# The last two batches of layer 0 in a program of their own, with banks and buffers of their own, and the waits before the experts' loads

## The chip, the cores and the metric

One core of one Trainium2 chip runs the kernel. The metric is the device time of one execution in microseconds (us), median of three runs. Times of instructions come from one profiled execution and count from the start of its span.

## The reference

Two layers over x of 8 batches x 256 rows x 256 columns, float32. Layer 0 is attention with 16 heads of 16 (a mask that shows each block of 64 rows itself and what is before it), then a mixture of experts: each row chooses 2 of 8 experts. Layer 1 is attention with 16 heads of 64 and a dense feed-forward with a low-rank part. What the change touches is the seam between layer 0's attention and its experts:

```
x = x + tanh(g_xattn[0]) * attention(layernorm(x), ctx)
n = layernorm(x);  xn = rms_norm(n, norm_scale)
scores = xn @ w_router.T;  top 2 of 8, softmax over the two
expert e: down_e( u * silu(gate) ),  u, gate = split(up_e(xn))
x = x + tanh(g_ffn[0]) * (sum over the two of weight * expert(xn) + n)
```

## The kernel before

The kernel has three parts, each a block in which every engine has its own program, and all engines meet at a barrier (L222 and L980 in the trace) between two parts. Engines order each other by semaphores, in an order written out by hand.

**Part A, attention of layer 0 and routing** (`phase_a`). It goes over batches b = 0 to 7 in slots p = 0 to 7, one pair of heads in each. Beside the heads of batch b run the end of batch b-1 ("post": inverse sums rT, their broadcast bc, the output projections wo0 and wo1, statistics) and the routing of batch b-2 ("tail": normalised rows xs, their transpose x2T, the router rt, first and second choice, rank within the expert, positions, scatter). Lists PE_A, ACT_A and DVE_A name which job stands in which slot. Batches 2 to 6 are one hardware loop; batch 7, and the rests of batches 6 and 7 (`batch(B, ...)` and `batch(B + 1, ...)`), follow unrolled.

Jobs take their turns in few PSUM banks: the projections, x2T and the value product in bank 6, rT, bc, wo0, wo1, rt and rank in bank 7. So each of these waits until the one before has been read out, also in the rest, where banks 0 to 5 are no longer used by heads. There is one buffer each of xp (the rows after attention), xs, their statistics and the positions pos4.

The routing writes to memory: GpSimd scatters each batch's rows of xs into `rows_in` with four indirect DMAs (L435), by positions that depend on the count of rows each expert had so far (`base`). The next batch's xs waits until the batch before has been scattered (L601), and GpSimd's root work for a batch (`post_root`) stands behind the scatter of the batch before it. GpSimd also adds the normalised rows to x (`post_skip`: two tensor_scalar and an addition).

When the counts are final, SP pads the end of each expert's rows with zeros: eight DMAs of 128 rows, each with a row number loaded from memory first (L344, L345), and waits for all of them (L346). GpSimd waits for all scatters (L470). DVE builds tables of which tile of 128 rows belongs to which expert (L754 to L787), and then moves the positions and forms the mixing weights (L790 to L806), for which ScalarE takes an exponential (L566). Then comes the barrier.

**Part B, the experts** (`experts_program`). 39 tiles of 128 rows. SP loads a tile of `rows_in` into xg (L1025), PE transposes it (L1110), multiplies it with w_up (L1118), ScalarE and DVE form the product, PE transposes and multiplies with w_dn (L1130).

**Part C, layer 1**, starts behind the barrier at the end of B.

Of the kernel before, what the change touches and what calls it, by code (L numbers as in the profile page):

```python
# [30 lines left out]
ACT = mybir.ActivationFunctionType  # L31
# [7 lines left out]
P = 128  # L39
# [4 lines left out]
NH = 16  # L44
# [122 lines left out]
def build(nc, x, ctxT, g_x, g_f, Wq0, bq0, Wk0, bk0, Wv0, bv0, Wo0, bo0, nscale, w_routerT, w_upT, w_downT,  # L167
          Wq1, Wkv1, Wo1, bo1, wiT, bi, woT, bo3, loraAT, loraB, gate_wT, gate_b, out):
    with ExitStack() as whole:
# [27 lines left out]
        scattered = sem("scattered")  # L197
# [16 lines left out]
def phase_a(nc, v):  # L214
# [7 lines left out]
    with ExitStack() as ctx:  # L222
# [52 lines left out]
        padi = sb("padi", [1, E], I32)  # L275

# [17 lines left out]
        hot_ready, pos_ready, padded = sem("hot_ready"), sem("pos_ready"), sem("padded")  # L294
# [7 lines left out]
        crow_ready, sel_done = sem("crow_ready"), sem("sel_done0")  # L302

        def keep_free(eng, b, p):
# [9 lines left out]
        def _(sp):  # L314
# [28 lines left out]
            for e in range(E):  # L343
                row = sp.value_load(padi[0:1, e:e + 1], min_val=0, max_val=PAD_ROW - P)  # L344
                sp.dma_start(rows_in[bass.ds(row, P), :], zrow[:]).then_inc(padded, 16)  # L345
            sp.wait_ge(padded, 16 * E)  # L346

        @block.gpsimd
        def _(pool):
# [58 lines left out]
            def post_root(b0):  # L408

                w = lnw2  # L410
                pool.wait_ge(stats2_ready, b0 + 1)
                if later(b0):
                    pool.wait_ge(xs_ready, b0)
                step.hold()
                step.done(pool.tensor_scalar(w[:, 0, :], mv2[:, :, 1], 1.0 + RMS_EPS, RMS_EPS * LN_EPS, ALU.mult, ALU.add))
                pool.tensor_tensor(w[:, 1, :], w[:, 0, :], nhalf[:], ALU.pow).then_inc(root2_ready, 1)
                step.done(pool.tensor_scalar(w[:, 2, :], mv2[:, :, 1], LN_EPS, None, ALU.add))
# [13 lines left out]
            def scatter(b0):  # L431
                pool.wait_ge(pos_ready, b0 + 1)
                step.hold()
                for j in range(2 * TT):
                    pool.indirect_dma_start(rows_in, bass.IndirectOffsetOnAxis(ap=pos4[:, j:j + 1], axis=0),  # L435
                                            xs[:, j % TT, :], None).then_inc(scattered, 16)
# [31 lines left out]
            batch(B, True, True, False)  # L468
            batch(B + 1, True, False, False)
            pool.wait_ge(scattered, 16 * (2 * NT + 1))  # L470

        @block.scalar
        def _(act):
# [10 lines left out]
            def consume(f, job, bt):  # L484

                r = f.bank(job)
# [75 lines left out]
            batch(B, True, True, False, heads=False)  # L562
            batch(B + 1, True, False, False, heads=False)
# [5 lines left out]
        def _(dve):  # L569
# [28 lines left out]
            def expert_rows(b0):  # L598

                dve.wait_ge(root2_ready, b0 + 1)  # L600
                dve.wait_ge(scattered, b0 * (32 * TT) + 16)  # L601
                for t in range(TT):
                    ins = dve.tensor_scalar(xs[:, t, :], xp[:, t, :], mv2[:, t, 0:1], lnw2[:, 1, t:t + 1],
                                            ALU.subtract, ALU.mult)
# [18 lines left out]
            def consume(f, job, bt):  # L623
                r = f.bank(job)
# [9 lines left out]
                if job in ("wo0", "wo1"):  # L634
                    t = int(job[2])
                    dve.wait_ge(x_shifted, bt + 1)
                    dve.wait_ge(xp_used, bt + 1)
                    dve.scalar_tensor_tensor(out=xp[:, t, :], in0=r[:, 0:D], scalar=gates[:, 0:1], in1=tile_of(bt)(t),
                                             op0=ALU.mult, op1=ALU.add).then_inc(f.taken_of(job), 1)
                    f.wait_taken(dve, job, bt)  # L640
                    step.done(dve.bn_stats(st2[:, t, :], xp[:, t, :]))
                    step.hold()
                    ins = dve.bn_aggr(mv2[:, t, :], st2[:, t, :])
# [16 lines left out]
            def ranks(bt):  # L660

                f, job = fam["route"], "rank"
                r = f.bank(job)
# [6 lines left out]
            def positions(bt):  # L670
# [7 lines left out]
                dve.wait_ge(scattered, bt * (32 * TT) + 16)  # L678
                dve.tensor_copy(pos_all[:, :, bass.ds(bt * TT, TT)], posf[:])
                dve.tensor_copy(pos4[:], posf[:].rearrange("p c t -> p (c t)")).then_inc(pos_ready, 1)  # L680
# [69 lines left out]
            batch(B, True, True, False, heads=False)  # L750
            batch(B + 1, True, False, False, heads=False)

# [36 lines left out]

            move = small[:, 40:48]  # L790
            moved = tab2[:, 0:2 * NT * E].rearrange("p (i e) -> p i e", e=E)
            all_rows = pos_all[:].rearrange("p c t -> p (c t)")
            dve.tensor_copy(moved[:, :, E - 1], all_rows)
            step.done(dve.tensor_scalar(move, tiles, float(P), float(CAP), ALU.mult, ALU.subtract))
            for e in range(1, E):
                ins = dve.tensor_scalar(moved[:, :, e - 1], moved[:, :, E - 1], float(CAP * e), move[:, e - 1:e],
                                        ALU.is_ge, ALU.mult)
            step.done(ins)
            step.done(dve.tensor_reduce(small[:, 112:144], moved, AX.X, ALU.add))
            step.done(dve.tensor_copy(all_rows, small[:, 112:144]))  # L800

            dve.wait_ge(mixes_done, 2)
            step.done(dve.tensor_scalar(mix[:, 0, :], gap[:], 1.0, None, ALU.add))
            step.done(dve.reciprocal(mix[:, 0, :], mix[:, 0, :]))
            step.done(dve.tensor_scalar(mix[:, 0, :], mix[:, 0, :], gates[:, 2:3], None, ALU.mult))
            step.done(dve.tensor_tensor(mix[:, 1, :], mix[:, 0, :], gap[:], ALU.mult))  # L806

        @block.tensor
        def _(pe):
            mm = pe.matmul  # L810

            def fill(f, job, bt):

                r = f.bank(job)
                f.wait_free(pe, job, bt)
# [25 lines left out]
                if job == "bc":  # L841
                    if later(bt):
# [3 lines left out]
                if job in ("wo0", "wo1"):  # L846
                    t = int(job[2])
                    if t == 0 and later(bt):
# [3 lines left out]
                if job == "x2T":  # L852
                    pe.wait_ge(xs_ready, bt + 1)
                    if not isinstance(bt, int) or bt + 2 < B:
                        fam["proj"].wait_taken(pe, "qk1", bt + 2)
                    else:
                        pe.wait_ge(out_taken, B * 2 - 1 + bt + 2 - B)
                    for c in range(DC):
                        for t in range(TT):
                            o = c * S + t * P  # L860
                            ins = pe.transpose(r[:, o:o + P], xs[:, t, c * P:c * P + P], ident[:])
                if job == "rt":
                    fam["turn2"].wait_taken(pe, "x2T", bt)
                    if not isinstance(bt, int) or bt + 1 < B:
                        fam["post"].wait_taken(pe, "rT", bt + 1)
                    else:
                        fam["post"].wait_taken(pe, "wo1", bt)
# [4 lines left out]
                if job == "rank":  # L872
                    pe.wait_ge(hot_ready, bt + 1)
                    if not isinstance(bt, int) or bt + 1 < B:
# [94 lines left out]
            batch(B, True, True, False, heads=False)  # L969
            batch(B + 1, True, False, False, heads=False)  # L970
# [13 lines left out]
def experts_program(nc, v, ctx):  # L984

    bank, ident, ns, row_tab, exp_tab = (v[k] for k in ("bank", "ident", "ns", "row_tab", "exp_tab"))
    w_up, w_dn, rows_in, rows_out = (v[k] for k in ("w_up", "w_dn", "rows_in", "rows_out"))
    sb = lambda name, shape, dt=F32: ctx.enter_context(nc.sbuf_tensor(name, shape, dt))
# [33 lines left out]
    def _(sp):  # L1022
# [3 lines left out]

        load(0, 0, 0)
# [60 lines left out]
    def _(dve):  # L1088
        def gated(i, u):
            dve.wait_ge(silu_ready, i + 1 + 2)  # L1090
            dve.tensor_tensor(hh[:, u, :], U_BANK[u][:], sg[:, u, :], ALU.mult).then_inc(h_ready, 1)  # L1091

# [822 lines left out]
```

## Time and profile before

| | us |
|---|---|
| median of 3 runs | 1174.2 (1173.53 to 1175.45) |
| the profiled execution | 1175.77 |
| its span, first to last instruction | 1173.9 |
| PE busy | 1050.2 (89%) |
| DVE busy | 678.2 (58%) |
| ScalarE busy | 494.6 (42%) |
| GpSimd busy | 196.5 (17%) |
| mean granted clock of TensorE | 0.958 |

A busy share is a mean over the three parts. In the timelines below a row gives the start, the length from the first to the last of its instructions, the engine, the line and the operation, with what it writes and reads, and in brackets the idle time before it with what ended it. PE is the tensor engine, DVE the vector engine, ACT ScalarE, POOL GpSimd; "q" behind an engine is its sequencer.

### The profile page before, as it was taken

Reading aid. Unit: us, or ns where it says so; the run is one execution under the profiler, and the core shown is the slowest. Engines: PE = TensorE matmul, PEld = TensorE weight load, DVE = VectorE, ACT = ScalarE, POOL = GpSimd, SP = SyncE. Lnnn points to the kernel's source line nnn. Section 1 sums busy time; section 2 is a strip of 40 time slices with the busy share of each in tenths; the row PEclk is TensorE's granted clock in tenths of the full one; section 3 lists DMA queues with packets and bytes.
Section 4 is the critical chain, followed back from the end, with each engine's and each line's share of the span. In section 5 each row is a group of like instructions: output and inputs, shape, how many; then the busy total and the mean of one; then the engine's idle time right before and its main releaser. Section 6 shows DMA issues by size and latency. Waiting matters only on the chain. (4 is left out here: it accounts for less than half of the span.)

```text
span 1173.9 us, 23583 instructions
## 1 busy us (share of the span) xinstructions
PE 1050.2 (89%) x7574; PEld 787.2 (67%) x7575; DVE 678.2 (58%) x1584; ACT 494.6 (42%) x1649; POOL 196.5 (17%) x252
## 2 busy tenths in 40 slices
PE   3699999972899999992899999999999999999987
PEld 2466666651566666662677788787887878878765
DVE  2356777764122222225667786777867778676653
ACT  1477878850222222223553543434434344343312
POOL 4114455534000000006311000011000110000000
PEclk9799999995899999995999999999999999999998
DMA  8700000002311111116000000001000010000000
GB/s 276 289 11 28 27 27 27 27 19 74 116 45 47 47 45 45 45 36 224 1 29 1 28 1 12 25 0 36 0 10 26 0 36 0 9 1 1 10 9 10
DMA packets 38770, 49.84 MB, mean 42 GB/s; under 512 B 6432, under 2 KB 33440, under 8 KB 38720
## 3 DMA queue, kind: packets, MB, share of 16 engines
q1 hardware_dynamic: 34352, 40.28, 10.3%
q0 software_dynamic: 3120, 8.52, 2.2%
q8 instruction: 29, 0.48, 0.2%
q10 hardware_dynamic: 1248, 0.40, 0.1%
q14 instruction: 21, 0.17, 0.0%
HBM read 36.60 MB, written 12.58 MB: 42 GB/s over the span
## 5 line engine op out<-in xcount | busy, mean ns | idle before, releaser
L1438 ACT ACTIVATE prob<-heads_bank,nmax 128x256 f32<-128x256 f32 x256 | 119.6, 476 | 142.5 <-DVE nmax L1682 142.5
L1118 PE MATMUL heads_bank<-w_up,xgT 128*128 x236 | 110.5, 605 | 0.8 <-ACT xgT L1064 0.8
L1091 DVE TENSOR_TENSOR hh<-heads_bank,sg 128x512 f32<-128x512 f32 x39 | 27.0, 692 | 140.8 <-ACT sg L1070 140.8
L523 ACT ACTIVATE prob<-heads_bank,nmax 128x128 f32<-128x128 f32 (+1 forms) x256 | 104.8, 436 | 4.1 <-DVE nmax L716 3.2
L1688 DVE COPY wv<-heads_bank 128x512 f32<-128x512 f32 x128 | 87.6, 684 | 9.5 <-PE heads_bank L1827 8.4
L1682 DVE TENSOR_REDUCE nmax<-heads_bank 128x2 f32<-128x512 f32 x128 | 82.0, 682 | 18.1 <-PE heads_bank L1838 16.5
L1827 PE MATMUL heads_bank<-ident,prob 128*128 128x128 f32 x512 | 84.1, 287 | 3.2 <-DVE wv L1688 3.1
L1827 PEld LDWEIGHTS heads_bank<-ident,prob 128*128 128x128 f32 x512 | 53.8, 141 | 36.8 <-issue 20.0
L1118 PEld LDWEIGHTS heads_bank<-w_up,xgT 128*128 128x128 f32 x236 | 44.3, 195 | 49.7 <-issue 49.7
L1130 PE MATMUL bank<-w_dn,hT 128*128 x312 | 73.9, 380 | 0.9 <-DVE hT L1098 0.9
L1851 PE MATMUL heads_bank<-wv,V 128*64 128x256 f32 x512 | 69.4, 392 | 0.0
L1413 ACT ACTIVATE pre<-pre 128x256 f32<-128x256 f32 x64 | 26.7, 418 | 96.6 <-DVEq L1638 96.6
L1301 POOL TENSOR_SCALAR lnw<-mv 128x2 f32<-128x2 f32 x16 | 3.5, 222 | 377.1 <-DVE mv L1480 220.6
L919 PE MATMUL heads_bank<-kT,qz 32*64 32x64 f32 (+3 forms) x1024 | 58.7, 318 | 7.5 <-ACT prob L523 6.0
L1593 DVE TENSOR_TENSOR qk_lo<-bank,qk_hi 128x512 fp32r<-128x512 f32 x64 | 44.2, 691 | 30.5 <-ACT qk_hi L1396 29.3
L1130 PEld LDWEIGHTS bank<-w_dn,hT 128*128 128x128 f32 x312 | 56.3, 190 | 7.6 <-issue 1.6
L1809 PE MATMUL bank<-wd,hT 128*128 128x256 f32 x256 | 59.1, 385 | 2.4 <-DVE hT L1572 2.4
L715 DVE TENSOR_REDUCE nmax<-heads_bank 128x2 f32<-128x256 f32 x64 | 26.7, 418 | 55.2 <-PE heads_bank L919 52.2
L1784 PE MATMUL bank<-wo,wk 128*128 128x256 f32 x256 | 58.0, 379 | 0.6 <-DVE xp L1612 0.6
L523 ACT ACTIVATION_READ_ACCUMULATOR prob<-heads_bank,nmax 128x1 f32 x256 | 56.9, 222 | 0.0
L1809 PEld LDWEIGHTS bank<-wd,hT 128*128 128x128 f32 x256 | 48.5, 194 | 9.0 <-issue 2.8
L1784 PEld LDWEIGHTS bank<-wo,wk 128*128 128x128 f32 x256 | 47.5, 190 | 6.9 <-DVE xp L1612 1.0
(299 smaller groups left out, 2689.7 us busy)
## 6 DMA issues: line engine op xcount, KB each, us to landing
w_up<-w_upT SPq DMA_DIRECT2D x8, 1024.0 KB, 14.1
xg<-rows_in SPq DMA_DIRECT2D x39, 128.0 KB, 2.0
rows_out<-yy SPq DMA_DIRECT2D x39, 128.0 KB, 1.7
w_dn<-w_downT SPq DMA_DIRECT2D x8, 512.0 KB, 12.2
cT<-ctxT SPq DMA_DIRECT2D x8, 256.0 KB, 2.8
cT_raw<-ctxT SPq DMA_DIRECT2D x8, 256.0 KB, 2.7
out<-ob SPq DMA_DIRECT2D x8, 256.0 KB, 2.2
x_all<-x SPq DMA_DIRECT2D x1, 1792.0 KB, 10.7
```

The costliest lines, as they stand in the source:

```text
L523: return act.activation(prob[:, 2 * (p % 2) + i, c0:c1], S_BANK[2 * (p % 2) + i][:, c0:c1], ACT.Exp, bias=nmax[:, p % 2, t, i:i + 1], accu ...
L919: ins = mm(S_BANK[j][CHUNK * n:CHUNK * n + CHUNK, o0:o0 + seen], qz[rows, c, a, q0:q0 + CHUNK], kT[rows, c, 0:seen], start=True, stop=True)
L1118: ins = pe.matmul(o[:], xgT[:, u, c * P:c * P + P], w_up[:, bass.ds(e * (DC * 2 * HID) + (c * 2 * HID + half * HID), HID)], start=c == 0, ...
L1130: ins = pe.matmul(Y_BANK[:, 0:D], hT[:, u, c * P:c * P + P], w_dn[:, bass.ds(e * (HC * D) + c * D, D)], start=c == 0, stop=c == HC - 1)
L1438: ins = act.activation(prob[:, s % 4, t * S:t * S + S], S_BANK[s % 2][:, t * S:t * S + S], ACT.Exp, bias=nmax[:, s % 4, t:t + 1], accum_ou ...
L1593: dve.tensor_tensor(qk[1][:, p % 2, :], r[:], qk[0][:, p % 2, :].bitcast(F32), ALU.subtract).then_inc(taken, 1)
L1682: dve.tensor_reduce(nmax[:, (s + h) % 4, :], S_BANK[h][:].rearrange("p (t k) -> p t k", t=TT), AX.X, ALU.max, negate=True).then_inc(nmax_r ...
L1688: dve.tensor_copy(pT[:, (s - 2) % NPT1, :], T_BANK[:]).then_inc(pT_taken, 1)
L1784: ins = mm(r[:, 0:D], oTn[:, g, t * P:t * P + P], wo[:, g, :], start=g == 0, stop=g == NP1 - 1)
L1809: ins = mm(r[:, 0:D], hT[:, c, t * P:t * P + P], wd[:, c, :], start=c == 0, stop=c == FC - 1)
L1827: ins = pe.transpose(o[:, kt * S + t * P:kt * S + t * P + P], p[:, t * S + kt * P:t * S + kt * P + P], ident[:])
L1851: ins = mm(O_BANK[HD1 * j:HD1 * j + HD1, 0:S], V[:, g // 2 % 2, kt, g % 2 * P + HD1 * j:g % 2 * P + HD1 * j + HD1], pT[:, (2 * g + j) % NP ...
```

## The change

The two unrolled rests are replaced, on every engine, by a program of their own. In it the jobs go to banks that heads no longer use: x2T to bank 0, rt of batch 6 to bank 1, wo0 and wo1 to banks 2 and 3, rank of batch 6 to bank 4, rt of batch 7 to bank 5, rank of batch 7 to bank 1. The last batch gets its own xp and xs (laid over the probabilities and the queries, which are dead by then), statistics, root work and positions. DVE does the second choice, ranks and positions of batch 6 after both projections of batch 7. GpSimd does the root work of batch 7 before the scatter of batch 6. Batch 7's skip goes to ScalarE as x * scale + bias.

ScalarE takes four of the eight paddings, after the counts. No engine waits in part A for scatters or paddings to land; SP waits for them at the start of part B, before its first load. The moving of positions and the mixing weights go to DVE's program of part B.

```diff
@@ phase_a
+        xp_last = prob[:].rearrange("p g k -> p (g k)")[:, 0:TT * D].rearrange("p (t d) -> p t d", t=TT)
+        xs_last = qz[:].rearrange("p c a s -> p (c a s)")[:, 0:TT * D].rearrange("p (t d) -> p t d", t=TT)
...
+        def pad(eng, experts):
+            for e in experts:
+                row = eng.value_load(padi[0:1, e:e + 1], min_val=0, max_val=PAD_ROW - P)
+                eng.dma_start(rows_in[bass.ds(row, P), :], zrow[:]).then_inc(padded, 16)
@@ sync
-            for e in range(E):
-                row = sp.value_load(padi[0:1, e:e + 1], min_val=0, max_val=PAD_ROW - P)
-                sp.dma_start(rows_in[bass.ds(row, P), :], zrow[:]).then_inc(padded, 16)
-            sp.wait_ge(padded, 16 * E)
+            pad(sp, range(0, E // 2))
@@ gpsimd
+            def last_skip():
+                w = lnw2_last
+                pool.tensor_scalar(w[:, 5, :], w[:, 4, :], 1.0, None, ALU.add)
+                step.done(pool.tensor_tensor(w[:, 6, :], w[:, 4, :], mv2_last[:, :, 0], ALU.mult))
+                pool.tensor_scalar(w[:, 6, :], w[:, 6, :], -1.0, None, ALU.mult).then_inc(skip_ready, 1)
...
-            batch(B, True, True, False)
-            batch(B + 1, True, False, False)
-            pool.wait_ge(scattered, 16 * (2 * NT + 1))
+            post_skip(B - 2)
+            post_root(B - 1)
+            last_skip()
+            scatter(B - 2)
+            scatter(B - 1)
@@ scalar
+            act.wait_ge(pT_ready, N * 2 - 1)
+            act.copy(pT[:, 2 * KEPT_AT[NPAIR - 1], :], T_BANK[0][:, 0:384]).then_inc(pT_first, 1)
+            consume(fam["turn2"], "x2T", B - 2, S_BANK[0])
+            act.wait_ge(out_ready, B * 2)
+            fam["post"].wait_taken(act, "bc", B - 2)
+            act.copy(oT[:, 1, :], O_BANK[:, 0:S]).then_inc(out_taken, 1)
+            consume(fam["turn2"], "x2T", B - 1, S_BANK[0])
+            act.wait_ge(skip_ready, 1)
+            for t in range(TT):
+                act.activation(x_all[:, (B - 1) * TT + t, :], xp_last[:, t, :], ACT.Identity,
+                               bias=lnw2_last[:, 6, t:t + 1], scale=lnw2_last[:, 5, t:t + 1])
+            act.wait_ge(tables_done, 2)
+            act.wait_ge(pads_done, 1)
+            pad(act, range(E // 2, E))
@@ vector
                 dve.wait_ge(root2_ready, b0 + 1)
-                dve.wait_ge(scattered, b0 * (32 * TT) + 16)
+                if not last(b0):
+                    dve.wait_ge(scattered, b0 * (32 * TT) + 16)
...
+            dve.wait_ge(probs_ready, B * NH)
+            invert(1)
+            for k in (NPAIR - 2, NPAIR - 1):
+                keep_free(dve, B - 1, k + 1) if k < NPAIR - 1 else keep_free(dve, B, 0)
+                dve.wait_ge(pT_ready, N * 2 + 2 * (k + 1 - NPAIR))
+                dve.tensor_copy(pT[:, 2 * KEPT_AT[k] + 1, :], T_BANK[1][:, 0:384]).then_inc(pT_last, 1)
+            expert_rows(B - 2)
+            consume(fam["post"], "rT", B - 1)
+            consume(fam["post"], "bc", B - 1)
+            consume(fam["route"], "rt", B - 2, S_BANK[1])
+            for t in range(TT):
+                consume(fam["post"], f"wo{t}", B - 1, S_BANK[2 + t])
+            second_choice(B - 2)
+            expert_rows(B - 1)
+            ranks(B - 2, T_BANK[0])
+            positions(B - 2)
+            consume(fam["route"], "rt", B - 1, T_BANK[1])
+            second_choice(B - 1)
+            ranks(B - 1, S_BANK[1])
+            positions(B - 1)
@@ tensor
+            turn(B, 0)
+            turn(B, 1)
+            fill(fam["turn2"], "x2T", B - 2, S_BANK[0])
+            fill(fam["post"], "rT", B - 1)
+            values(1, B - 1, False, False, False)
+            fill(fam["post"], "bc", B - 1)
+            fill(fam["route"], "rt", B - 2, S_BANK[1])
+            for t in range(TT):
+                fill(fam["post"], f"wo{t}", B - 1, S_BANK[2 + t])
+            fill(fam["route"], "rank", B - 2, T_BANK[0])
+            fill(fam["turn2"], "x2T", B - 1, S_BANK[0])
+            fill(fam["route"], "rt", B - 1, T_BANK[1])
+            fill(fam["route"], "rank", B - 1, S_BANK[1])
@@ experts_program, sync
+        sp.wait_ge(v["scattered"], 16 * (2 * NT + 1))
+        sp.wait_ge(v["padded"], 16 * E)
         load(0, 0, 0)
         load(1, 1, 0)
@@ experts_program, vector: what stood at L790 to L806 in part A, word for word, ahead of gated(0, 0)
```

## Rows read from the trace of the kernel before

**Rows 1.** The page's part 4: the chain that ended last, share of the span by engine.

```profile
PE 38%; DVE 5%; ACT 2%; issue 1%; ACTq 0%; DVEq 0%
```

**Rows 2.** Timeline of PE: start us, us, engine, line, op, [idle before <-releaser].

```profile
294.62 0.66 PE L1110 MATMUL heads_bank<-ident,xg 128*128 128x128 f32 x2 [16.01 <-DMA xg<-rows_in]
```

**Rows 3.** Instructions of line L222, the barrier: durations ns, then start us.

```profile
L222 POOLq DRAIN  x1: 2772/2772/2772, 287.1 to 287.1; - x1
...
L222 SPq DRAIN  x1: 7/7/7, 291.4 to 291.4; - x1
```

**Rows 4.** Timeline of SP (its DMA issues), 236:300.

```profile
280.79 9.05 SPq L345 DMA_DIRECT2D rows_in<-zrow  x8
```

**Rows 5.** DMA issues of 230:305: count, KB each, median us to landing.

```profile
rows_in<-zrow SPq DMA_DIRECT2D x8, 128.0 KB, 1.7
```

**Rows 6.** Timeline of DVE, 236:300.

```profile
250.91 0.47 DVE L638 SCALAR_TENSOR_TENSOR xp<-bank,gates,x_all 128x256 f32<-128x256 f32 x1
...
251.99 0.18 DVE L643 BATCH_NORM_AGGREGATE mv<-st 128x2 f32<-128x6 f32 x1
...
254.24 0.49 DVE L722 COPY pT<-bank 128x384 f32<-128x384 f32 x1
...
259.95 0.69 DVE L632 TENSOR_TENSOR oTn<-oT,bank 128x512 f32<-128x512 f32 x1
...
270.74 0.73 DVE L603 TENSOR_SCALAR xs<-xp,mv,lnw 128x256 f32<-128x256 f32 x2 [1.84 <-DMA rows_in<-xs,pos]
...
275.52 0.17 DVE L647 COPY lg<-bank 128x16 f32<-128x16 f32 x1 [4.05 <-PE bank L870]
...
276.77 0.17 DVE L654 SCALAR_TENSOR_TENSOR rw<-oh,lg 128x16 f32<-128x16 f32 x1
...
278.11 0.15 DVE L658 TENSOR_TENSOR gap<-r 128x2 f32<-128x2 f32 x1
...
279.58 0.16 DVE L680 CAST pos<-posf 128x4 uint32<-128x4 f32 x1
...
285.60 0.17 DVE L787 CAST exp_tab<-small 1x40 int32<-1x40 f32 x1
...
288.62 0.17 DVE L806 TENSOR_TENSOR mix<-mix,gap 128x16 f32<-128x16 f32 x1
```

**Rows 7.** Timeline of PE, the tail of batches 6 and 7.

```profile
254.27 0.63 PE L861 MATMUL bank<-ident,xs 128*128 128x128 f32 x4 [0.56 <-issue]
...
254.82 0.61 PE L840 MATMUL bank<-ident,rinv 128*16 128x128 f32 x4
...
255.91 1.51 PE L943 MATMUL bank<-pT,V 128*32 128x256 f32 x32 [0.48 <-ACT x2T L492]
...
257.35 1.06 PE L870 MATMUL bank<-wr,x2T 128*128 128x8 f32 x8
...
258.77 0.47 PE L845 MATMUL bank<-rT,sel 128*128 128x256 f32 x2 [0.36 <-DVE lg L647]
...
271.58 1.09 PE L861 MATMUL bank<-ident,xs 128*128 128x128 f32 x4 [3.98 <-issue]
...
273.64 1.84 PE L870 MATMUL bank<-wr,x2T 128*128 128x8 f32 x8 [0.97 <-issue]
```

**Rows 8.** Busy time by stretch; the granted clock (PEclk) is third from the right.

```profile
260.00:264.00 4.00, 1.38 (x8) 1.17 (x9) 2.83 (x17) 0.00 (x0) 0.00 (x0) 0.58 0.00 0
```

**Rows 9.** Timeline of POOL, 236:300.

```profile
252.67 0.72 POOL L416 TENSOR_TENSOR lnw<-lnw,nhalf 128x2 f32<-128x2 f32 x1
...
254.95 0.30 POOL L420 TENSOR_SCALAR lnw<-lnw,gates 128x2 f32<-128x2 f32 x1 [0.21 <-POOLq L163]
...
280.57 1.11 POOL L435 DMA_INDIRECT rows_in<-xs,pos  x1 [4.54 <-DVE pos L680]
...
284.52 0.96 POOL L435 DMA_INDIRECT rows_in<-xs,pos  x1 [0.30 <-issue]
```

**Rows 10.** Instructions of line L479: durations ns.

```profile
L479 ACTq DMA_DIRECT2D wo<-Wo x1: 981/981/981, 2.7 to 2.7; - x1
```

More of the change, by code:

```diff
@@ L302, in phase_a, with last, of @@
         crow_ready, sel_done = sem("crow_ready"), sem("sel_done0")
+        skip_ready = sem("skip_ready0")
+        def last(b):
+            return isinstance(b, int) and b == B - 1
+        def of(b, mine, final):
+            return final if last(b) else mine
         def keep_free(eng, b, p):
@@ L787, in _ @@
             dve.tensor_copy(exp_tab[:], nxt[0:1, :]).then_inc(mixes_done, 1)
[L790 to L806, printed above, removed]
         @block.tensor
@@ L810, in _, with fill @@
             mm = pe.matmul
-            def fill(f, job, bt):
-                r = f.bank(job)
-                f.wait_free(pe, job, bt)
+            def fill(f, job, bt, r=None):
+                own = r is None
+                if own:
+                    r = f.bank(job)
+                    f.wait_free(pe, job, bt)
                 if job == "xT":
@@ L841, in fill @@
                 if job == "bc":
-                    if later(bt):
+                    if later(bt) and not last(bt):
                         fam["route"].wait_taken(pe, "rt", bt - 1)
@@ L847, in fill @@
                     t = int(job[2])
-                    if t == 0 and later(bt):
+                    if t == 0 and not own:
+                        f.wait_taken(pe, "bc", bt)
+                    elif t == 0 and later(bt):
                         fam["route"].wait_taken(pe, "rank", bt - 1)
@@ L852, in fill @@
                 if job == "x2T":
+                    rows = of(bt, xs, xs_last)
                     pe.wait_ge(xs_ready, bt + 1)
-                    if not isinstance(bt, int) or bt + 2 < B:
+                    if own:
                         fam["proj"].wait_taken(pe, "qk1", bt + 2)
-                    else:
-                        pe.wait_ge(out_taken, B * 2 - 1 + bt + 2 - B)
                     for c in range(DC):
@@ L860, in fill @@
                             o = c * S + t * P
[L861 removed]
+                            ins = pe.transpose(r[:, o:o + P], rows[:, t, c * P:c * P + P], ident[:])
                 if job == "rt":
                     fam["turn2"].wait_taken(pe, "x2T", bt)
[L864 removed]
+                    if own:
                         fam["post"].wait_taken(pe, "rT", bt + 1)
[L866 to L867 removed]
                     for t in range(TT):
@@ L873, in fill @@
                     pe.wait_ge(hot_ready, bt + 1)
-                    if not isinstance(bt, int) or bt + 1 < B:
+                    if own:
                         fam["post"].wait_taken(pe, "bc", bt + 1)
@@ L987, in experts_program @@
     w_up, w_dn, rows_in, rows_out = (v[k] for k in ("w_up", "w_dn", "rows_in", "rows_out"))
+    tab2, small, pos_all, mix, gap, gates = (v[k] for k in ("tab2", "small", "pos_all", "mix", "gap", "gates"))
     sb = lambda name, shape, dt=F32: ctx.enter_context(nc.sbuf_tensor(name, shape, dt))
@@ L1091, in gated @@
             dve.tensor_tensor(hh[:, u, :], U_BANK[u][:], sg[:, u, :], ALU.mult).then_inc(h_ready, 1)
+        step = Steps(dve, sem("vec_step_b"))
+        tiles_of = small[:, 48:56]
+        move = small[:, 40:48]
+        moved = tab2[:, 0:2 * NT * E].rearrange("p (i e) -> p i e", e=E)
+        all_rows = pos_all[:].rearrange("p c t -> p (c t)")
+        dve.tensor_copy(moved[:, :, E - 1], all_rows)
+        step.done(dve.tensor_scalar(move, tiles_of, float(P), float(CAP), ALU.mult, ALU.subtract))
+        for e in range(1, E):
+            ins = dve.tensor_scalar(moved[:, :, e - 1], moved[:, :, E - 1], float(CAP * e), move[:, e - 1:e],
+                                    ALU.is_ge, ALU.mult)
+        step.done(ins)
+        step.done(dve.tensor_reduce(small[:, 112:144], moved, AX.X, ALU.add))
+        step.done(dve.tensor_copy(all_rows, small[:, 112:144]))
+        dve.wait_ge(v["mixes_done"], 2)
+        step.done(dve.tensor_scalar(mix[:, 0, :], gap[:], 1.0, None, ALU.add))
+        step.done(dve.reciprocal(mix[:, 0, :], mix[:, 0, :]))
+        step.done(dve.tensor_scalar(mix[:, 0, :], mix[:, 0, :], gates[:, 2:3], None, ALU.mult))
+        step.done(dve.tensor_tensor(mix[:, 1, :], mix[:, 0, :], gap[:], ALU.mult))
         gated(0, 0)
```

59 lines of the change are left out of this document (32 added, 27 removed).

## The prediction

> **What bounds the kernel now.** I read the page's chain first, then the waits of the tensor engine, then the two barriers, then the timelines of each engine between 250 and 296 us. The chain that ended last [rows 1] is tensor-engine work and does not reach back into layer 0 at all, so what the change can give is decided by one number: when the first transpose of the experts starts. It starts at 294.62 after 16.01 us of idle, released by the load of xg [rows 2]. From there the experts and layer 1 follow with the tensor engine dense, so a shift of that start should pass to the end one to one.
>
> What holds that start is the block barrier. The reader is to see that SP's drain, at 291.4, comes last, and that GpSimd's drain alone takes 2.77 us and ends at 287.1 + 2.77 = 289.9 [rows 3]. SP is last because it issues eight paddings one by one: 9.05 us from 280.79, so (9.05 - 0.33) / 7 = 1.25 us apart (I take 0.33 for the last issue), and then waits for the last to land, 1.7 us after its issue at 289.5 [rows 4, 5]. Those paddings wait for batch 7's counts, whose positions end at 279.58 + 0.16 = 279.74 [rows 6]. Behind that lies batch 7's own routing: its normalised rows started at 270.74 and waited for a scatter to land (the row names the DMA), then 8.3 us of transpose, router, two choices, rank and positions, one engine at a time, with the tensor engine at half clock [rows 6 to 8].
>
> **The end of batch 7's routing.** I rebuild the new order from the same operations.
>
> Up to the last turn nothing moves. Then DVE does reciprocal, last copy of pT and batch 6's rows in another order, with the rows now last. The group ended at 254.24 + 0.49 = 254.73 [rows 6]; with 0.2 for the bank the rows end at 254.9, about 0.8 later than before. PE: transposes of batch 6's rows and rT took from 254.27 to 254.82 + 0.61, so 1.16: 256.1 [rows 7]. The value matmuls 1.51: 257.6; before they had to wait for ScalarE to empty the output bank, which now isn't shared. bc 0.5: 258.1 (ScalarE's copy of the head output and DVE's two parts of rT lie beside these). In the old order bc had to wait for batch 6's logits to be taken from the same bank and came at 258.77; that wait goes. The product oTn 0.69 + 0.05: 258.85 (before: 260.64). PE does batch 6's router beside it, 1.06, and is done at 259.15; then both output projections back to back, each four matmuls of the width of bc's two, so an estimate of 0.95 each from bc's row, ready at 260.1 and 261.1.
>
> DVE now carries it. Logits and first choice, 276.77 - 275.52 = 1.25, from 259.2: 260.45. Twice residual, statistics and mean, each from 250.91 to 251.99 + 0.18, so 1.26: 262.97. Second choice of batch 6, 276.77 to 278.11 + 0.15, so 1.49: 264.46. GpSimd's root for batch 7 comes 252.67 + 0.72 - 252.17 = 1.22 after the statistics [rows 9], at 264.19, and is hidden behind the second choice. The rows of batch 7, 0.73, into a buffer of their own: **265.2, against 271.47**. The wait for the scatter's landing (1.84 in the row) goes; what is late next is DVE itself, by 0.3 only, then the root. From here I keep the old interval to the positions, 279.74 - 271.47 = 8.27, half clock included: **273.5**. That is 6.2 us earlier.
>
> Batch 6 pays for it: its ranks and positions now stand behind both projections and batch 7's rows. Rank, ranks and positions take at most 279.74 - 278.26 = 1.5, so they end by 266.7, well later than before. Who waits for that is GpSimd's queue. GpSimd does the root work of batch 7 first, done 254.95 + 0.30 - 252.17 = 3.08 after the statistics, at 266.05, then three small operations of the skip (about 0.35 each, a little over the 0.30 of the last row's operation, with a step wait: 1.0) to 267.1, at most 0.83 of start, then four scatters. Four scatters take from 280.57 to 284.52 + 0.96, so 4.91: they end by 272.8, 0.7 before batch 7's positions. So they are off the path, but with little room.
>
> **Scatter, drain, barrier.** First scatter of batch 7 at 273.5 + (280.57 - 279.74 = 0.83), end after 4.91: 279.2. Before, GpSimd then waited for the landing and drained from 287.1. That wait moves to SP's load queue. The drain isn't removed: 2.77 from about 279.25 ends at 282.0. I have no row of a drain straight after a scatter; its bounds are nothing (all that the drain waited for was over) and 2.77 after the landing, which came 287.1 - 285.48 = 1.6 after the last scatter. I take 2.77 from the end of the last scatter, since it is the row of the same engine and place.
>
> The others at the barrier: DVE's tables take 285.60 + 0.17 - 279.74 = 6.03, so 279.5. The rest of DVE's work, to 288.62 + 0.17, about 3.1 us, moves behind the barrier. It costs nothing there: DVE's first product waits for the up-projection, which begins only after the xg load. Without the move DVE would arrive at 282.6 and be the last, by 0.5. SP's four paddings are issued by 273.5 + 1.05 + 3 x 1.25 + 0.33 = 278.6 and land at 280.0.
>
> ScalarE has new work: two activations of 128x256 for the skip of batch 7 (in place of three wide operations of GpSimd), which wait for 267.1 and end near 268, before the counts exist; then four paddings, then the exponential of the gaps, which is queued behind them, and DVE's mix behind that, with nothing on the path. A padding from ScalarE with a row register isn't in the trace. Its nearest rows are SP's 1.25 and a plain issue on ScalarE of 0.98 [rows 10]; I take 1.25 and bounds of 1.0 and 2.0. They land at 273.5 + 1.4 + 3c + 1.7, which is 280.35 for 1.25 and 282.6 for 2.0. So c has to pass 1.8 before SP waits for them behind the barrier.
>
> After the barrier the same steps follow: from SP's drain at 291.4 to the first transpose 3.2 us, and 0.1 for two more waits of SP, ahead of the first load. 282.0 + 3.3 = 285.3 to 285.4, against 294.62: **9.2 us less**. Of these, 6.2 come from batch 7's chain and 3.0 from SP's paddings and waits leaving the barrier.
>
> The profiled execution took 1175.77 with a span of 1173.9; it would take 1166.6. It lies 1.6 over the median of the runs, 1174.2, so the median comes to **1165.0**. The semaphores, the three small buffers and the unrolled code of the last two batches I cost at nothing; the old tail was unrolled as well.
>
> **A rule that speaks against it.** Eight paddings from one queue were 1.25 apart, while each landed 1.7 after its issue; so they overlapped, and what counted was the issue [rows 4, 5]. The Trainium skill, DMA: Bandwidth & Descriptors, section Issuing engines are not separate DMA queues, says that DMAs started on several engines share the same 16 DMA engines, and that starting them from more engines saves only the sequencer's time, which it calls usually small beside the DMA. The row and this "usually" differ: here the sequencer's time is nearly all of it.
>
> **Rivals.**
> 1. The tensor engine keeps its full clock up to batch 7's router. Before, the mean granted clock was 0.58 in 260 to 264 [rows 8], after a stretch in which it sat idle; in the new order it is dense to 261.1. The transposes would take 0.63 instead of 1.09 and the router 1.06 instead of 1.84: 1.24 more, 10.4 in all, 1163.8. Against it: it idles again from 261.1 to about 264.4.
> 2. The drain counts from the landing: 1.6 later, 7.6 in all, 1166.6. For it: the only row stands behind such a wait.
> 3. The paddings become the last to land, as if splitting them saved nothing: they took 11.5 us from the positions to the landing (291.2 against 279.74), so 273.5 + 11.5 = 285.0, and SP loads then, behind an open barrier; gain 6.2, 1168.0. Against it: the 1.25 between issues.
> 4. The change doesn't do what it says: batch 7's chain isn't shortened (the half clock hits the projections too, or the routing waits on something that I don't see), and only the barrier's part is left, 3.1: 1171.1. Half of that lost too would be no change.
> 5. Slower: ScalarE's paddings. If one costs c there, the first transpose passes 294.62 once 276.6 + 3c passes 291.5, so from c = 5.0 on; at 6 the kernel takes 3 us more, 1177. Only a register load or an issue five times SP's would do it; the plain issue of 0.98 speaks against it.
>
> **How the numbers follow.** Forecast 0.54; rival 1 0.13; rival 2 0.12; rival 3 0.09; rival 4 0.08, of which 0.03 ends within the noise; slower 0.04. A measurement tells 0.2%, 2.3 us. So faster 0.93, same 0.03, slower 0.04. The lower end: no drain, so that SP waits only for the landing at 279.2 + 1.6 = 280.8, 1.3 more, and rival 1's 1.24 with a few tenths: 1162.2. The upper end: rival 3 with ScalarE at its upper bound or the projections at half clock (0.8): 1168.8. The likeliest case's own range is 1164 to 1166.3.
>
> **What would show it.** Right: the first transpose at 285.4 give or take 0.7; batch 7's rows on DVE ending near 265.2 without a wait for a DMA; positions of batch 7 near 273.5; the last arrival at the barrier GpSimd's drain, at 282.0, no longer SP; SP's first load released by the barrier and not by a landing; four paddings of ScalarE 1.25 apart; experts and layer 1 of equal length as before. Wrong: a gap on GpSimd of under 0.8 between the two groups of scatters (then the queue of eight is the path); the first load waiting for a landing; a matmul of batch 7's routing at another clock than I assumed; or a first transpose at 285 with an end that has moved by less.

## The result, and the profile after

The changed kernel takes 1166.3 us in the median of four runs (1164.75 to 1168.23), the kernel before 1174.0: ratio 0.9933, interval 0.9921 to 0.9946, 7.8 us less. In two later jobs the same kernel had medians of 1164.1 and 1164.8 against 1174.2 and 1174.3 (0.9918 both times, 0.9904 to 0.9932 and 0.990 to 0.9936), so 9.5 to 10.1 us less. The forecast was 1165.0.

The profiled execution took 1168.23 with a span of 1166.4. First the timeline of the tensor engine after the change, around the seam. The rows with `ident,prob` are the last turn, the six transposes of the last pair's probabilities; `pT,V` are the value matmuls.

```profile
253.92 0.42 PE L949 MATMUL bank<-ident,prob 128*128 128x128 f32 x1
...
255.71 1.12 PE L909 MATMUL heads_bank<-ident,xs 128*128 128x128 f32 x4 [1.37 <-DVE xs L646]
...
257.58 2.68 PE L989 MATMUL bank<-pT,V 128*32 128x256 f32 x29
...
267.35 1.11 PE L909 MATMUL heads_bank<-ident,qz 128*128 128x128 f32 x4 [0.44 <-DVE qz L646]
...
269.39 1.88 PE L916 MATMUL bank<-wr,x2T 128*128 128x8 f32 x8 [0.93 <-ACT x2T L519]
...
287.54 0.66 PE L1190 MATMUL heads_bank<-ident,xg 128*128 128x128 f32 x2 [13.22 <-DMA xg<-rows_in]
289.01 6.25 PE L1198 MATMUL heads_bank<-w_up,xgT 128*128 x8 [0.82 <-ACT xgT L1124]
```

The first transpose of the experts is at 287.54, against 294.62 [rows 2]. The clock is at half already within the last turn, whose last four transposes take 0.42 each where they took 0.27 before, and it stays there through the values: these matmuls, 1.51 before [rows 7], take 2.68 and a little more (29 of the 32 are in the row; all together 3.10). The busy times by stretch show where the clock fell and rose. A row gives the stretch, its length, the busy time of PE, PE's weight loads, DVE, ACT and POOL with their instructions, and then the granted clock, third from the right:

```profile
252.00:253.00 1.00, 0.00 (x0) 0.02 (x1) 0.65 (x4) 0.87 (x4) 0.36 (x2) 1.00 0.00 0
253.00:254.00 1.00, 0.99 (x6) 0.93 (x6) 0.20 (x1) 0.21 (x1) 0.83 (x3) 0.61 0.00 0
254.00:256.00 2.00, 0.63 (x4) 0.29 (x3) 1.21 (x3) 0.27 (x1) 1.57 (x3) 0.50 0.00 0
256.00:258.00 2.00, 2.00 (x15) 1.28 (x17) 0.17 (x1) 0.84 (x2) 1.97 (x2) 0.50 0.00 0
258.00:260.00 2.00, 2.00 (x29) 1.15 (x21) 0.66 (x2) 0.00 (x0) 1.27 (x1) 0.50 0.03 8
260.00:262.00 2.00, 1.93 (x14) 1.61 (x13) 1.09 (x4) 0.37 (x1) 0.00 (x0) 0.99 0.00 0
```

The timeline of DVE after the change answers rows 6:

```profile
254.92 0.73 DVE L646 TENSOR_SCALAR xs<-xp,mv,lnw 128x256 f32<-128x256 f32 x2
...
260.83 0.69 DVE L675 TENSOR_TENSOR oTn<-oT,bank 128x512 f32<-128x512 f32 x1 [2.14 <-ACT oT L596]
...
266.56 0.73 DVE L646 TENSOR_SCALAR qz<-prob,mv_last,lnw_last 128x256 f32<-128x256 f32 x2
...
271.30 0.17 DVE L692 COPY lg<-bank 128x16 f32<-128x16 f32 x1 [3.00 <-PE bank L916]
...
275.29 0.16 DVE L726 CAST pos_last<-posf 128x4 uint32<-128x4 f32 x1
...
281.13 0.17 DVE L851 CAST exp_tab<-small 1x40 int32<-1x40 f32 x1
...
287.32 0.18 DVE L1171 TENSOR_TENSOR mix<-mix,gap 128x16 f32<-128x16 f32 x1
```

Batch 7's rows (into the region of qz) start at 266.56 with no wait for a DMA; before, they started at 270.74 behind a scatter. Its positions end at 275.45 instead of 279.74. The mixing weights end at 287.50, behind the barrier, with nobody waiting. GpSimd's timeline, and then the instructions of the barrier (durations ns, then start us):

```profile
276.26 0.96 POOL L453 DMA_INDIRECT rows_in<-qz,pos_last  x1 [1.98 <-DVE pos_last L726]
...
280.05 0.96 POOL L453 DMA_INDIRECT rows_in<-qz,pos_last  x1 [0.30 <-issue]
```

```profile
L222 POOLq DRAIN  x1: 6627/6627/6627, 277.5 to 277.5; - x1
L222 SPq DRAIN  x1: 123/123/123, 280.5 to 280.5; - x1
L222 DVEq DRAIN  x1: 299/299/299, 281.0 to 281.0; - x1
L222 ACTq DRAIN  x1: 244/244/244, 281.3 to 281.3; - x1
```

GpSimd's drain now ends last, at 277.456 + 6.627 = 284.08: its sequencer is at it while the scatters still run, so what is to be read is its end, 3.07 after the end of the last scatter at 281.01. SP, last before [rows 3], is there at 280.6. Four paddings each on the timelines of SP and ScalarE, 1.2 to 1.3 us apart, took [rows 4]'s 9.05 down to:

```profile
276.50 3.94 SPq L328 DMA_DIRECT2D rows_in<-zrow  x4
```

```profile
276.74 4.12 ACTq L328 DMA_DIRECT2D rows_in<-zrow  x4
```

### The profile page after: what moved, and what is told of

Same layout as the page of the kernel before. It is cut to its first block and busy times, and to the rows that moved or that the text cites. A ratio compares the mean times of both kernels' runs of the same rounds, so it can differ in the third digit from the quotient of the medians.

```text
span 1166.4 us, 23575 instructions
## 1 busy us (share of the span) xinstructions
PE 1048.4 (90%) x7574; PEld 786.5 (67%) x7575; DVE 677.9 (58%) x1584; ACT 496.6 (43%) x1651; POOL 193.1 (17%) x252
## 5 line engine op out<-in xcount | busy, mean ns | idle before, releaser
L1889 PE MATMUL bank<-wd,hT 128*128 128x256 f32 x256 | 59.3, 386 | 2.4 <-DVE hT L1652 2.4
```

The source lines that it names most:

```text
L1889: ins = mm(r[:, 0:D], hT[:, c, t * P:t * P + P], wd[:, c, :], start=c == 0, stop=c == FC - 1)
```

## The experiments

An execution as a whole is a poor measure here: in 14 profiled executions the last turn of layer 0 ended anywhere from 250.9 to 254.5, the work up to it being untouched, but for eight idle transposes in three kernels below. So I cut every profile at four marks: the last turn's end, the end of batch 7's positions, the experts' first transpose, their last w_dn matmul. The clock column is when the granted clock first fell to half, counted from the last turn's end. The turn itself lies outside these stretches: it took 0.84 to 0.85 in thirteen executions and 1.33 in the first profile of the changed kernel, where the clock fell within it.

| kernel, execution | turn to positions | positions to transpose | sum | experts | clock falls | median us |
|---|---|---|---|---|---|---|
| before | 26.04 | 14.88 | 40.92 | 233.75 | 6.9 | 1174.0 |
| before_again | 26.03 | 14.90 | 40.93 | 233.72 | 6.9 | 1173.8 |
| after | 21.11 | 12.09 | 33.20 | 233.67 | -1.1 | 1166.3 |
| after_again | 19.05 | 12.03 | 31.08 | 233.60 | 10.3 | 1164.1 |
| after_third | 20.69 | 12.09 | 32.78 | 233.50 | 1.5 | 1164.8 |
| seam_only | 26.04 | 12.77 | 38.81 | 233.18 | 6.9 | 1171.0 |
| chain_only | 23.34 | 14.71 | 38.06 | 233.68 | 0.5 | 1167.7 |
| pool_wait | 20.44 | 13.96 | 34.39 | 234.07 | 0.9 | 1166.9 |
| sp_pads | 20.67 | 14.42 | 35.09 | 233.97 | 1.4 | 1167.6 |
| tables_in_a | 19.05 | 12.64 | 31.69 | 233.40 | 10.6 | 1165.1 |
| warm_tail | 17.86 | 12.26 | 30.12 | 232.52 | 14.0 | 1163.0 |
| warm_seam | 20.68 | 12.23 | 32.90 | 230.91 | 1.6 | 1164.3 |
| warm_both | 17.86 | 13.85 | 31.71 | 230.85 | 13.4 | 1163.6 |
| warm_both_again | 18.61 | 14.29 | 32.90 | 230.88 | 11.7 | 1162.5 |

**The kernels as they are.** No edit.

> The kernel before, unchanged, for a second profile. The last turn of layer 0 has ended between 250.9 and 254.5 us in the executions so far, though the code up to it does the same in all of them. Theory A (the front of the kernel varies by itself): it ends anywhere from 250 to 255 here too, and the stretches behind it are as in the first profile: 26.0 to batch 7's positions, 14.9 from there to the first transpose, 233.7 for the experts. Theory B (the change moved the front): it ends within 0.3 of 253.7.

> The changed kernel once more, timed in more rounds. Its four runs so far were 1164.8, 1164.8, 1167.7 and 1168.2 us. Theory A (clock): which of the two it is, is set by whether the tensor engine falls to half clock in the last turn of batch 7 (as in the profiled execution, where it cost about 2 us by 260 us and batch 7's positions came at 275.45 instead of 273.5). Then runs fall in two groups about 2 to 3.5 us apart, median 1165 to 1168. Theory B (noise of another origin): one group, spread evenly, and the profile shows the half clock at 253 in any of them.

> The changed kernel a third time, as the base for the other two on the same chip. From positions to first transpose 12.0 to 12.1; from the last turn to the positions 19.0 if the values run at full clock, 21.1 if at half; the median between 1164 and 1166.3.

The front varies by itself (251.3 here against 253.7, theory A), and the kernel before repeats its tail to 0.02 us. The granted clock goes with the front: the same stretch in `before` and in `before_again`, the same kernel, has

```profile
55.00:60.00 5.00, 5.00 (x30) 3.00 (x29) 1.02 (x2) 2.87 (x12) 0.00 (x0) 0.50 0.00 0
```

```profile
55.00:60.00 5.00, 5.00 (x60) 3.33 (x58) 2.06 (x5) 2.88 (x12) 0.00 (x0) 0.82 0.01 3
```

In the first the clock was back at full at 62.6, in the second at 56.8, and the last turn ended 2.4 earlier. The changed kernel's tail varies: 33.20, 31.08, 32.78, nearly all of it ahead of the positions. In after_third the clock rose again in the middle of the values, which took 2.81, so 20.69 lies between the 19.0 and 21.1 that were expected. Of after_again's two theories neither came out whole. Two groups of runs did not appear, as its five timed runs lie within 2 us, and the half clock at 253 did not come in every profile. Likely the fall of the clock has no fixed place and the front's own spread is on top. after_again shows what the order gives while the clock holds up to batch 7's transposes. PE's timeline, and busy times by stretch:

```profile
252.26 0.66 PE L909 MATMUL heads_bank<-ident,xs 128*128 128x128 f32 x4 [1.36 <-DVE xs L646]
...
253.29 1.46 PE L989 MATMUL bank<-pT,V 128*32 128x256 f32 x29
...
281.97 0.66 PE L1190 MATMUL heads_bank<-ident,xg 128*128 128x128 f32 x2 [13.16 <-DMA xg<-rows_in]
```

```profile
252.00:253.00 1.00, 0.74 (x6) 0.57 (x7) 0.20 (x1) 0.05 (x1) 0.78 (x2) 1.00 0.00 0
253.00:254.00 1.00, 1.00 (x27) 0.86 (x29) 0.47 (x2) 0.79 (x2) 1.00 (x2) 1.00 0.00 0
```

**One part alone.** `seam_only` is the kernel before with (shortened, ... for what is left out)

```diff
-            for e in range(E): ...            # SP: eight paddings
-            sp.wait_ge(padded, 16 * E)
+            pad(sp, range(0, E // 2))         # ScalarE: pad(act, range(E // 2, E))
-            pool.wait_ge(scattered, 16 * (2 * NT + 1))
+        sp.wait_ge(v["scattered"], ...); sp.wait_ge(v["padded"], 16 * E)   # part B, ahead of load(0)
```

and DVE's last two steps in part B; `chain_only` is the changed kernel with exactly these taken back.

> The kernel before with only the seam's part: four paddings on ScalarE, waits for scatters and paddings moved to SP's queue of part B, moving of positions and mixing weights moved to part B; the tails of batches 6 and 7 as before. Theory A: positions of batch 7 stay at 279.7, last scatter ends 285.5, GpSimd's drain 3.07 behind it (as after) 288.6, first transpose 3.5 later at 292.0: 2.6 us less than before, 1171.4. Theory B (the drain counts from the landing, 1.6 later): 1.0 us less, 1173. If the seam is worth 4 us or more, batch 7's chain gave less than I think.

> The changed kernel with the seam as before: SP issues all eight paddings and waits for them in part A, GpSimd waits for its scatters there, and DVE moves positions and forms the weights in part A. Theory A: everything shifts with batch 7's positions, which come 4.3 us earlier than before with the half clock in the last turn and 6.2 without: 1168.0 to 1169.9, SP's drain last at the barrier. Theory B (GpSimd's eight scatters in a row take over): first transpose no more than 3 us earlier, 1171 or more.

The seam alone took 2.1 us off the stretches and 3.2 off the median (0.9973, 0.9964 to 0.9983). The stretches had been expected to lose 2.6. GpSimd's drain ended 3.01 behind its last scatter, as theory A has it, but from its end to the first transpose it was 4.03 and not 3.5, as the first load landed 2.8 after its issue, where it is 2.2 in the first profile of the changed kernel. The chain alone: 2.9 off in the profiled execution, 6.5 in the median (0.9946, 0.9934 to 0.9959). In that execution the clock fell 0.5 us after the last turn and stayed down to the experts; its values took 3.19 us and batch 6's router 1.71, where it is 0.96 at full clock:

```profile
254.49 2.77 PE L1007 MATMUL bank<-pT,V 128*32 128x256 f32 x29
257.19 0.80 PE L910 MATMUL bank<-rT,sel 128*128 128x256 f32 x2
257.79 1.71 PE L934 MATMUL heads_bank<-wr,x2T 128*128 128x8 f32 x8
```

Neither theory has the numbers. The positions came 2.7 earlier and not the 4.3 of theory A, the first transpose 2.9, which is inside theory B's bound of 3, and the median of 1167.7 is 0.3 under theory A's range. But theory B's reason is out: the stretch behind the positions is as before, 14.7, and GpSimd idled 1.97 between the two groups of scatters, so the eight scatters don't take over. What was lost was lost to the clock, ahead of the positions. That the sum of the two medians, 9.7, is near the whole's 10.1 in the same job says that the parts don't hide each other.

**What GpSimd's drain counts from.**

```diff
             scatter(B - 1)
+            pool.wait_ge(scattered, 16 * (2 * NT + 1))
```

> The changed kernel with one wait more: GpSimd waits for the landing of all scatters at the end of part A, ahead of its drain. In the profiled executions of the changed kernel the drain ended 3.0 to 3.1 us after the last scatter. Theory A (the drain is a fixed piece of work after GpSimd's last instruction): it now ends 1.5 + 2.8 = 4.3 after the last scatter, and the stretch from batch 7's positions to the first transpose grows from 12.0 to 13.3 us. Theory B (the drain waits for the scatter's own end, whatever stands before it): it still ends 3.1 after the last scatter, and the stretch stays at 12.0.

The barrier's instructions, and PE's row:

```profile
L222 POOLq COMPARE_BRANCH  x1: 38/38/38, 279.0 to 279.0; - x1
L222 POOLq DRAIN  x1: 2772/2772/2772, 279.1 to 279.1; - x1
```

```profile
285.70 0.66 PE L1191 MATMUL heads_bank<-ident,xg 128*128 128x128 f32 x2 [15.09 <-DMA xg<-rows_in]
```

The last scatter ended at 277.30, its landing let the drain start at 279.1, and it took its 2.77 again and ended 4.6 after the scatter: theory A. The stretch grew from 12.1 to 13.96, more than the 13.3 expected, since the landing came 1.7 and not 1.5 later in this execution and the load took 0.3 longer.

**Who pads.** `pad(sp, range(E))` in part A, none on ScalarE, waits as changed.

> The changed kernel with all eight paddings on SP again; it still waits for them in part B only. Theory A (the issue is what counts, 1.25 us each): the last padding lands 11.3 us after batch 7's positions, while GpSimd opens the barrier 8.8 after them. SP issues its last at 9.9, arrives last, and loads behind the landing: the stretch from positions to first transpose grows from 12.0 to 11.3 + 3.3 = 14.6. Theory B (the 16 DMA engines are shared and splitting saves nothing): the stretch stays at 12.0.

SP's timeline, the barrier's instructions, PE's row:

```profile
272.81 8.90 SPq L328 DMA_DIRECT2D rows_in<-zrow  x8
...
283.84 1.47 SPq L1080 DMA_DIRECT2D xg<-rows_in  x2
```

```profile
L222 POOLq DRAIN  x1: 6432/6432/6432, 273.8 to 273.8; - x1
...
L222 SPq DRAIN  x1: 123/123/123, 281.8 to 281.8; - x1
```

```profile
286.18 0.66 PE L1187 MATMUL heads_bank<-ident,xg 128*128 128x128 f32 x2 [15.56 <-DMA xg<-rows_in]
```

SP comes last again, 10.1 after the positions where GpSimd's drain ends at 8.4, and its load then follows the last padding's landing. The stretch is 14.42 against 12.06, theory A to 0.2: splitting the issue is worth 2.4 us of the seam. The Trainium skill, DMA: Bandwidth & Descriptors, section Issuing engines are not separate DMA queues, grants a second engine only the sequencer's time and calls that usually small beside the DMA; the trace agrees with the first half and not with the second, as eight issues take 8.9 us and one landing 1.7.

**DVE's last steps back in part A.** L790 to L806 of before stand behind the tables again.

> The changed kernel with the moving of positions and the mixing weights in part A again. Theory A (DVE then ends 9.1 us after batch 7's positions, GpSimd's drain 8.6): DVE is the last at the barrier and the stretch from positions to first transpose is 12.5 instead of 12.0; the time doesn't change measurably. Theory B (DVE's work behind the barrier is not free): the stretch from first transpose to the end of the experts is shorter than 233.6.

DVE's drain ended 9.14 after the positions and the stretch is 12.64, 0.55 more: theory A. The median of 1165.1 can't be told from 1164.8. The experts took 233.40, so this work is free behind the barrier.

**Keeping the tensor engine busy.** The edits add transposes of the identity into banks that hold nothing, 8 after each of the last two turns, 16 after wo1 and 5 after batch 7's x2T (`warm_tail`), or 64 after the last rank and 24 ahead of the experts' first transpose (`warm_seam`), or all, with 70 for 64 (`warm_both`):

```diff
             turn(B, 1)
+            for _ in range(8):
+                pe.transpose(S_BANK[0][:, 0:P], ident[:], ident[:])
```

> The changed kernel with idle transposes of the identity into banks that hold nothing: 8 after the turn of pair 6, 8 after the turn of pair 7, 16 after the second output projection, 5 after the transposes of batch 7's rows. The output is the same. Theory A: the tensor engine keeps its full clock through the tail, so values take 1.51 instead of 2.68, batch 7's transposes 0.63 instead of 1.11 and its router 1.06 instead of 1.88; positions of batch 7 at 272.3 and no second group of runs: 1163.5 to 1164.5 in all runs. Theory B (the clock is not what costs): the idle transposes give nothing or hold up the work, 1166 or more.

> The changed kernel with 64 idle transposes after batch 7's rank and 24 ahead of the experts' first transpose, all on the tensor engine and into a bank that holds nothing. In every profile so far the tensor engine is at half clock at the start of part B and the first eight up-projection matmuls take 5.3 to 6.0 us from first to last start and end. Theory A (the half clock there follows from the idle stretch across the barrier): they take 3.6, and from the first transpose to the end the kernel is 2.5 us shorter, 876.2 instead of 878.8. Theory B: the half clock comes of something else at that place, and nothing is gained.

> The idle transposes of the tail and of the seam together (8, 8, 16, 5, then 70 and 24). Theory A: both gains add: from the end of the last turn to the first transpose 30.1 us, from there to the end 876.2, median 1160 to 1161, ahead of all kernels so far. Theory B (the idle transposes in front of the barrier or of the load come out late and hold up the first transpose): 1163 or more.

> The idle transposes of tail and seam (8, 8, 16, 5, 70, 24) once more, beside the changed kernel on one chip. Its experts took 230.85 us against 233.6, but GpSimd's drain ended 4.65 us after the last scatter instead of 3.1, which cost 1.6 at the first transpose. Theory A (that longer drain is chance): from positions to first transpose 12.2, median 3 to 4 us below the changed kernel's. Theory B (the idle transposes bring it): again 13.8, and the median is 1 to 2 us below.

PE's timeline of warm_tail:

```profile
254.36 1.04 PE L1018 MATMUL heads_bank<-ident 128*128 128x128 f32 x8
255.88 0.66 PE L909 MATMUL heads_bank<-ident,xs 128*128 128x128 f32 x4 [0.49 <-DVE xs L646]
...
265.47 0.65 PE L909 MATMUL heads_bank<-ident,qz 128*128 128x128 f32 x4 [0.44 <-DVE qz L646]
...
267.05 1.06 PE L916 MATMUL bank<-wr,x2T 128*128 128x8 f32 x8 [0.38 <-ACT x2T L519]
```

Batch 7's transposes and its router are at full clock and the positions come 17.86 after the last turn, 1.19 sooner than after_again and 3.25 sooner than after. The tensor engine's gaps before the last turn and before batch 6's transposes shrank from 1.20 and 1.37 to 0.32 and 0.49. In all three executions with these transposes after the turns the clock held through the values (1.68); without them it fell within -1.1 to 1.6 us of the last turn in six of eight executions of the new order, and in none of three of the old. The median, 1163.0, is below its neighbour's 1164.1, but its runs reach from 1161.6 to 1165.9, not the 1163.5 to 1164.5 of theory A, and overlap.

PE's timeline of warm_both_again:

```profile
268.72 10.07 PE L1018 MATMUL bank<-ident 128*128 128x128 f32 x70
281.63 2.81 PE L1227 MATMUL bank<-ident 128*128 128x128 f32 x24 [2.84 <-ACTq L1127]
284.28 0.38 PE L1200 MATMUL heads_bank<-ident,xg 128*128 128x128 f32 x2
285.48 3.70 PE L1208 MATMUL heads_bank<-w_up,xgT 128*128 x8 [0.82 <-ACT xgT L1134]
```

The first eight up-projection matmuls take 3.70 instead of 6.25, and the experts 230.9 instead of 233.6 in all three executions: theory A of warm_seam for this part. No run has the 24 without the 64 or 70, so which of them is needed isn't shown. (From first transpose to the end warm_seam took 877.5 and not 876.2, as the part behind the experts was 1.4 longer than in the first profile of the changed kernel; in warm_both it was 1.6 shorter.) But in both executions with 70 transposes GpSimd's drain ended 4.65 and 5.1 after its last scatter and not 3.07, which gives back 1.6 to 2.1 at the first transpose. With 64 it ended at 3.04. The barrier's instructions of warm_both_again:

```profile
L222 POOLq DRAIN  x1: 8691/8691/8691, 272.0 to 272.0; - x1
...
L222 PEldq DRAIN  x1: 2130/2130/2130, 276.7 to 276.7; - x1
```

So warm_both's median, 1163.6, is theory B's 1163 or more and not 1160 to 1161. Chance, theory A of warm_both_again, is unlikely, as the longer drain came in both executions; what ties the drain to the tensor engine isn't settled, as no run varied the number alone. One rival to the number is the tensor engine's late arrival: its own drain ended 8.3 and 8.8 after the positions in the two, and GpSimd's 1.9 behind it in both. In warm_seam it ended at 7.25, with GpSimd's 1.35 behind, so a fixed distance doesn't fit all three. warm_both_again, 1162.5 (0.9903, 0.9885 to 0.9922), is the lowest median of all and 2.3 below the changed kernel beside it, between the 1 to 2 of theory B and the 3 to 4 of theory A; the intervals overlap, so a version that beats the changed kernel is likely but not shown.

## Why the prediction came out as it did

Direction and size held, and so did the cause, batch 7's chain and the barrier: 1165.0 was forecast within 1162.2 to 1168.8, and the three medians are 1166.3, 1164.1 and 1164.8. That they lie so close around 1165.0 is in part luck. From the last turn to the first transpose the sum had 31.7; the profiles have 31.08 where the clock held and 33.20 and 32.78 where it fell early, so the sum is 0.6 too long for the one case and 1.1 to 1.5 too short for the other. In the first profile the first transpose came at 287.54, outside the 285.4 give or take 0.7 that was to show it. By its steps:

- **The first transpose decides, the rest follows one to one.** Held: the experts took 233.75 before and 233.50 to 233.67 after, and the part behind them changed by 0.4 to 0.6.
- **Up to batch 7's positions: 19.8 from the last turn.** Where the clock held up to batch 7's transposes it measured 19.05, with the order of DVE as worked out: rows 10.89 after the turn where I had 11.5, the rest 8.16 where I had 8.27. Batch 6's positions at 11.89 were earlier than my bound of 13.0.
- **The step that failed** is in this chain: that the matmuls from the last turn through the values run at full clock. I kept the half clock of before for batch 7's transposes and router alone, priced the values at 1.51, and thought of an earlier fall only for the projections, in the upper end and in rival 4. Two of three profiles of the changed kernel had it from the last turn on: 21.11 and 20.69, so 2.1 and 1.6 us more than 19.05. The values took 3.10 and 2.81. chain_only, where it did not rise again before the experts, shows 4.3 more. The idle transposes show that the clock is the cause: with them the values took 1.68 in all three executions, in the same order and with the same waits, and the positions came at 17.86 in two of them. What I overlooked stands in my own sum. Batch 6's rows come last on DVE, so the tensor engine now idles 1.37 before their transposes where it had idled 0.56 [rows 7], on top of the 1.20 before the last turn that both orders have. That this second gap is what tips it is argued, not shown: the idle transposes filled both gaps at once, and in the execution of the first result the clock fell 0.2 us into the last turn, ahead of that gap.
- **Scatters of batch 6 off the path.** Held, with 1.98 us between the groups in the first profile, where I gave 0.7.
- **Positions to first transpose, 11.9.** 12.03 and 12.09. Inside it the errors are small and cancel in part: the four scatters end 5.56 after the positions (5.74 in my sum), the drain ends 3.07 behind them (2.77), and from the barrier to the transpose it is 3.46 (3.3).
- **ScalarE's paddings at 1.25.** 1.26 apart, the last landed at 282.24 in the first profile, before the barrier. DVE's tables end 5.85 after the positions (6.03).
- **Rival 1, full clock for the router,** happened in no execution without idle transposes, and once in each of warm_tail and warm_both with them, where it gave 1.19 (1.24 worked out). **Rival 2** is refuted by pool_wait: the wait that it supposed costs 1.5 us more, and the changed kernel doesn't have it. **Rival 3** by sp_pads: the split is worth 2.4 us. **Rival 4** is out, as batch 7's positions come 4.9 to 7.0 sooner after the last turn. **Rival 5**: one padding on ScalarE costs as on SP.

## What to carry to other kernels

When an order is rebuilt by hand, go through the tensor engine's idle gaps as well as through the waits: here a gap had grown by 0.8 us on an engine with slack, the clock fell early in six of eight executions, and a few idle transposes told what that costs. A run of DMAs from one queue is priced by the distance of its issues, and a wait at a barrier by who comes last once it is gone: here a drain of GpSimd's. Where an untouched front moves the span by more than the change is worth, compare stretches between marks, and look at the granted clock in front of them.

## What was not expected of the hardware

- The same instructions up to the last turn of layer 0 ended at times 3.6 us apart in 14 executions (250.9 to 254.5), and the part behind the experts took from 643.6 (warm_both) to 646.6 (warm_seam) with the same code. The granted clock goes with both. In the eight executions where it was back at full, after a first stretch at half near 50 us, by 59.3, the last turn ended at 250.9 to 252.2; in the six where that came between 61.8 and 63.7, at 252.9 to 254.5. Behind the experts, 34 to 36 us at half clock went with 643.6 to 644.2, 37.5 with 645.0 to 645.6, and 41 to 42 with 645.4 to 646.6. Why the clock differs between executions isn't known.
- GpSimd's drain took 2.77 us each time that it stood behind a wait (before, chain_only, pool_wait) and ended 3.0 to 3.1 behind the last scatter otherwise. With 70 idle matmuls on the tensor engine it ended 4.65 and 5.1 behind; in sp_pads only 2.9, and in tables_in_a 3.8, which is 0.2 behind DVE's arrival.
- The half clock, once it fell early, rose again in the values at 5.7 us from the last turn in one execution, 4.3 to 5.1 in four, and in chain_only not before the experts.
